# A graph-attention layer: projection of one batch beside each adjacency chunk, and set-up and hand-over put in another order

## What was changed

One batch is projected behind each chunk instead of two behind every second one. VectorE's order in the loop becomes normalisation of a batch three ahead, then in a step's last chunk the taking of the top words, then the rows of this batch, then statistics. The transposition and spreading of scores leave the end of step 7: on TensorE they go into step 8, on VectorE behind the first `list_unit`. At the start the first block of `x` is loaded first; GpSimd's clearing of the whole gather area is gone except for its unused rest, which comes after `ident` and the iotas; `product`, `a_rows` and `spread` lie in other buffers, so that the loads of `a1` and `a2` wait for nothing; two one-row fills are replaced by the value of a whole fill; and statistics and normalisation of the first batches come ahead of the wait for `ident`.

```diff
-HEAD = BLOCKS // 2
+HEAD = BATCHES // CHUNKS
-        product = flat[:, at:at + (KD + 1) * D]...
+        unwritten = flat[:, at:]
+        product = flat_s1[:, 0:(KD + 1) * D]...
+        a_rows = flat_bound[:, 0:2 * D]...
+        spread = flat_bound[:, 2 * D:2 * D + P]...
 # sync
+            load_x(0)
             sp.dma_start(w_ext[:, 0:KD, 0:D], W1...)
-            sp.wait_ge(pool_consts, 1)
             sp.dma_start(a_rows[:, 0, :], a1...)
-            for m in range(3):
+            for m in range(1, 3):
                 load_x(m)
 # gpsimd
-            pool.memset(flat, 0.0).then_inc(pool_consts, 1)
             pool.memset(ident[:, :], 0.0).then_inc(ident_ready, 1)
...
+            pool.memset(unwritten, 0.0)
             pool.memset(weights[:, :, :, :], 0.0).then_inc(pool_consts, 1)
 # scalar
+            def rectify_beside(n):
+                if n + 1 < BATCHES:
+                    rectify(n + 1)
+                if n == 0:
+                    deviations(2)
+                elif n % 2 == 1 and (n + 5) // 2 < BLOCKS:
+                    deviations((n + 5) // 2)
+            rectify(0)
             for k in range(last_step + 1):
                 for c in range(CHUNKS):
                         take_signs(k * CHUNKS + c)
-                    if k < HEAD and c % 2 == 0:
-                        half_step(2 * k + c // 2)
+                    if k < HEAD:
+                        rectify_beside(k * CHUNKS + c)
 # tensor
                         add_signs(k, c, unit_of_step[k])
-                    if k < HEAD and c % 2 == 1:
-                        half_step(2 * k + c // 2)
+                    if k < HEAD:
+                        project(k * CHUNKS + c)
+                        if k * CHUNKS + c + 2 < BATCHES:
+                            turn(k * CHUNKS + c + 2)
+                    if k == HEAD and c == 0:
+                        pe.wait_ge(h_read, BATCHES)
+                        nc.tensor.transpose(s1_turned, s_cols[:, :, 1], ident[:, :])...
+                    if k == HEAD and c == CHUNKS - 1:
+                        spread_s1(0)
-                if k == HEAD - 1:
-                    pe.wait_ge(h_read, BATCHES)
-                    nc.tensor.transpose(s1_turned, s_cols[:, :, 1], ident[:, :])...
-                    spread_s1(0)
 # vector
-            def half_step(m):
-                take_rows(m * BLOCK)
-                if m + 3 < BLOCKS:
-                    take_stats(m + 3)
-                take_rows(m * BLOCK + 1)
-                if m + 2 < BLOCKS:
-                    norm(m + 2)
+            def project_beside(n):
+                if n + 3 < BATCHES:
+                    norm(n + 3)
+                if n % CHUNKS == CHUNKS - 1:
+                    take_top(n // CHUNKS, unit_of_step[n // CHUNKS])
+                take_rows(n)
+                if n % 2 == 0 and n // 2 + 3 < BLOCKS:
+                    take_stats(n // 2 + 3)
-            nc.vector.memset(column_lhs[:, :, :], 0.0)
+            nc.vector.memset(column_lhs[:, :, :], 1.0)
-            for row in (0, 32):
-                nc.vector.memset(column_lhs[row:row + 1, :, :], 1.0)
+            take_stats(0)
+            norm(0)
+            norm(1)
             dve.wait_ge(ident_ready, 2)
...
             if k in number:
                 list_unit(number[k], listing)
+                if k == HEAD - 1:
+                    begin_scores(setup)
```

More of the change, by code:

```diff
@@ L205, in gat_kernel @@
         at += 2 * KD * BATCH * P
[L206 to L210, removed]
+        unwritten = flat[:, at:]
+        flat_s1 = s1_spread[:, :, :, :].rearrange("p q j c -> p (q j c)")
+        product = flat_s1[:, 0:(KD + 1) * D].rearrange("p (k f) -> p k f", k=KD + 1)
+        flat_bound = bound[:, :, :, :].rearrange("p q j c -> p (q j c)")
+        a_rows = flat_bound[:, 0:2 * D].rearrange("p (k f) -> p k f", k=2)
+        spread = flat_bound[:, 2 * D:2 * D + P].rearrange("p (g b) -> p g b", b=BITS)
         ps = ctx.enter_context(nc.psum_tensor("ps", [P, 8, SUB], F32))
@@ L482, in deviations @@
                     .then_inc(std_ready, 1)
-            def half_step(m):
-                for n in range(BLOCK):
-                    rectify(m * BLOCK + n)
-                if m + 2 < BLOCKS:
-                    deviations(m + 2)
+            def rectify_beside(n):
[5 more added lines that the diff above has]
+                    deviations((n + 5) // 2)
             def exponents(t):
@@ L556, in project @@
                 last.then_inc(h_ready, 1)
[L558 to L562, removed]
             def number_columns(k, u):
@@ L627, in _ @@
             pe.wait_ge(ident_ready, 2)
-            for m in range(BLOCK):
+            for m in range(2):
                 turn(m)
@@ L639, in _ @@
                         add_signs(k, c, unit_of_step[k])
-                    if k < HEAD and c % 2 == 1:
-                        half_step(2 * k + c // 2)
+                    if k < HEAD:
[4 more added lines that the diff above has]
+                        pe.wait_ge(h_read, BATCHES)
+                        nc.tensor.transpose(s1_turned, s_cols[:, :, 1], ident[:, :]).then_inc(s1_turned_ready, 1)
+                    if k == HEAD and c == CHUNKS - 1:
+                        spread_s1(0)
                     if c == 0 and k - 2 in number and number[k - 2] < len(units) - 1:
@@ L648, in _ @@
                     turn_slots(len(units) - 1)
-                if k == HEAD - 1:
-                    pe.wait_ge(h_read, BATCHES)
-                    nc.tensor.transpose(s1_turned, s_cols[:, :, 1], ident[:, :]).then_inc(s1_turned_ready, 1)
-                    spread_s1(0)
                 for t in tiles(k + 1):
@@ L675, in norm @@
             def norm(m):
[L676 to L687, removed]
+                of, n = m // BLOCK, m % BLOCK
+                if n == 0:
+                    dve.wait_ge(std_ready, of + 1)
+                    nc.vector.reciprocal(rstd[:, of % 2, :], std[:, of % 2, :]).then_inc(rstd_order, 1)
+                    dve.wait_ge(rstd_order, of + 1)
+                if m >= 2:
+                    dve.wait_ge(turned_ready, m - 1)
+                for i in range(BATCH):
+                    j = n * BATCH + i
+                    last = nc.vector.tensor_scalar(normed[:, n, i, :], x_sb[:, m * BATCH + i, :],
+                                                   mean_var[:, of % 2, j, 0:1], rstd[:, of % 2, j:j + 1],
+                                                   ALU.subtract, ALU.mult)
+                last.then_inc(normed_ready, 1)
             def take_rows(m):
@@ L713, in end_projection, with begin_scores @@
                 nc.vector.tensor_scalar(extremes[:, 1:2], checks[:, 1:2], -1.0, None, ALU.mult).then_inc(extremes_ready, 1)
+            def begin_scores(setup):
                 dve.wait_ge(s1_turned_ready, 1)
@@ L870, in _ @@
                 nc.vector.tensor_copy(scaled[:, t, t * SPAN:(t + 1) * SPAN], column_of[:, :]).then_inc(scaled_ready, 1)
-            dve.wait_ge(pool_consts, 2)
+            dve.wait_ge(pool_consts, 1)
             nc.vector.tensor_copy(column[0:1, :], column_high[0:1, :])
@@ L881, in _ @@
             setup.link(nc.vector.tensor_tensor(bias_ext[:, S1:S1 + 1], bias_ext[:, S1:S1 + 1], b2_col[:, :], ALU.add))
-            take_stats(0)
             take_stats(1)
-            norm(0)
             take_stats(2)
-            norm(1)
-            dve.wait_ge(pool_consts, 3)
+            norm(2)
+            dve.wait_ge(pool_consts, 2)
             listing = Order(dve, list_order, passed)
@@ L894, in _ @@
                 if k < HEAD:
-                    for n in range(2):
-                        half_step(2 * k + n)
-                if k < STEPS:
+                    for c in range(CHUNKS):
+                        project_beside(k * CHUNKS + c)
+                elif k < STEPS:
                     take_top(k, unit_of_step[k])
```

## The computation

```python
def _L0_gnn_ref(inp, adj, W1, b1, a1, a2, b2):
    h = inp @ W1 + b1
    e = jax.nn.leaky_relu((h @ a1)[:, None] + (h @ a2)[None, :] + b2, 0.2)
    attention = jnp.where(adj > 0, e, jnp.float32(-1000000000000.0))
    attention = jax.nn.softmax(attention, axis=1)
    return jax.nn.elu(attention @ h)
h = jnp.maximum(_layernorm(x, axis=-1), 0.0)
x = x + _L0_gnn_ref(h, adj, W1, b1, a1, a2, b2)
```

## Where the time went without the edit

| | |
|---|---|
| median of three runs (lowest, highest) | 991.5 us (990.17, 994.36) |
| the profiled execution: its time, its span | 993.66 us, 991.9 us |
| busy: PE, ACT, POOL, DVE | 69%, 60%, 56%, 52% of the span |
| HBM traffic over the span | 365 GB/s |
| first `take_signs` starts | 30.18 us |
| last wait of the transfer queue for a free buffer ends | about 915 us |
| chain that ended last: `adj` transfers, DVE, PE, ACT | 35%, 20%, 19%, 12% of the span |

### Its profile

The page is one execution under the profiler, slowest core; times in us unless marked ns, Lnnn a source line. Parts: engine busy times, 40 slices in busy tenths (PEclk is TensorE's granted clock), DMA queues, the critical chain, the costliest instruction groups (busy, mean ns, idle before and its releaser), DMA issues.

```text
span 991.9 us, 9897 instructions
## 1 busy us (share of the span) xinstructions
PE 683.3 (69%) x2615; PEld 406.6 (41%) x2654; DVE 516.6 (52%) x1928; ACT 597.8 (60%) x498; POOL 554.1 (56%) x557
## 2 busy tenths in 40 slices
PE   0577777657568676677686877777886876677654
PEld 0454555224334353344442544334453533445343
DVE  6666563812383336513463238374644648677762
ACT  0565566657568666766766667666576666667311
POOL 4111111177727772677447761777777674777762
PEclk9999999879788799777988787879888987988777
DMA  7999988999999999999999999999999999999321
GB/s 228 358 352 347 347 299 288 350 385 392 363 371 372 391 392 382 374 388 373 357 366 393 382 360 355 384 389 365 368 363 373 363 365 345 374 366 357 109 61 47
DMA packets 115336, 337.09 MB, mean 340 GB/s; under 512 B 20084, under 2 KB 37351, under 8 KB 115280
## 3 DMA queue, kind: packets, MB, share of 16 engines
q1 hardware_dynamic: 78928, 277.50, 75.6%
q0 software_dynamic: 27136, 50.57, 15.7%
q10 hardware_dynamic: 9216, 8.39, 2.5%
HBM read 344.85 MB, written 16.81 MB: 365 GB/s over the span
## 4 chain that ended last, share of the span: by engine, by line
DMA 36%; DVE 20%; PE 19%; ACT 12%; issue 7%; POOL 5%; ACTq 0%; POOLq 0%; DVEq 0%
DMA adj_sb<-adj 35%; ACT signs L468 10%; PE ps L623 7%; PE ps L554 6%; DVE slots L765 6%; POOL gathered L451 4%; PE ps L583 4%; DVE winners L750 3%; DVE winners L767 3%; DVE merged L767 3%; PE ps L543 2%; ACT gathered L476 1%; DVE exp_out L832 1%; DMA gathered<-table,index 1%; POOL gathered L427 1%
## 5 line engine op out<-in xcount | busy, mean ns | idle before, releaser
L451 POOL DMA_INDIRECT gathered<-table,index x512 | 518.2, 1012 | 267.4 <-issue 152.3
L468 ACT ACTIVATE signs<-adj_sb,below 128x2048 bf16<-128x2048 int32 x256 | 505.4, 1998 | 174.1 <-DMA adj_sb<-adj 166.0
L583 PE MATMUL ps<-signs,scaled 128*128 128x512 bf16 (+2 forms) x996 | 282.2, 424 | 203.1 <-ACT signs L468 200.5
L623 PE MATMUL ps<-gathered,weights 128*128 128x258 f32 x1024 | 286.0, 442 | 16.1 <-DVE weights L815 13.0
L623 PEld LDWEIGHTS ps<-gathered,weights 128*128 128x128 f32 x1024 | 229.4, 227 | 83.3 <-DVE weights L815 28.9
L583 PEld LDWEIGHTS ps<-signs,scaled 128*128 128x128 bf16 (+2 forms) x1024 | 94.1, 107 | 361.6 <-ACT signs L468 261.9
L750 DVE MAX8 winners<-ps 128x8 f32<-128x128 f32 x512 | 107.6, 283 | 186.2 <-PE ps L583 186.2
L796 DVE TENSOR_TENSOR logits<-s_spread,gathered 128x64 f32<-128x64 f32 x64 | 14.4, 225 | 170.3 <-DMA gathered<-table,index 169.8
L439 POOL DMA_DIRECT2D table<-gathered x32 | 23.5, 735 | 133.8 <-DVE s_cols L698 133.8
L554 PE MATMUL ps<-w_ext,gathered 128*128 128x258 f32 x256 | 62.2, 385 | 10.9 <-ACT gathered L476 9.8
L500 ACT ACTIVATE relu_out<-ps,recip 128x256 f32<-128x256 f32 x64 | 29.9, 467 | 57.6 <-DVE recip L825 57.6
(11 more groups left out here) (90 smaller groups left out, 374.4 us busy)
## 6 DMA issues: line engine op xcount, KB each, us to landing
adj_sb<-adj SPq DMA_DIRECT2D x256, 1024.0 KB, 14.2
table<-gathered POOLq DMA_DIRECT2D x32, 257.0 KB, 7.1
x_sb<-x SPq DMA_DIRECT2D x16, 512.0 KB, 11.4
gathered<-table,index POOLq DMA_INDIRECT x512, 5.7
out<-result ACTq DMA_DIRECT2D x64, 128.0 KB, 6.6
w_ext<-L_gnn_W SPq DMA_DIRECT2D x1, 256.0 KB, 2.7
gathered<-L_gnn_a SPq DMA_DIRECT2D x2, 128.0 KB, 4.2
w_ext<-L_gnn_b SPq DMA_DIRECT2D x1, 128.0 KB, 3.0
```

Of the source, the lines that this page charges most:

```text
L451: pool.indirect_dma_start(out=gathered[:, t % RING, q, 0:ROW], out_offset=None, in_=table, in_offset=bass.IndirectOffsetOnAxis(ap=index[:, ...
L468: nc.scalar.activation(signs[:, n % SIGN_RING, :, :], adj_sb[:, n % ADJ_RING, :, :], ACT.Sign, bias=below[:, :]).then_inc(signs_done, 1)
L583: last = nc.tensor.matmul(sums[k % 2][rows, cols], scaled[:, at, 0:u.groups], signs[:, n % SIGN_RING, t, cols], start=False, stop=(at == u ...
L623: last = nc.tensor.matmul(out_ps[q], weights[:, q, i, :], gathered[:, t % RING, i, :], start=(i == 0), stop=(i == PAIRS - 1))
```

## A guess before measuring

The prediction took the head to be bound by a ring through TensorE, ScalarE and VectorE, not by transfers. Its three terms summed to 18 to 22 us, less a fifth 16.5 us, giving 975 us, range 965 to 985 us.

## Timing with the edit

Run time went down by 1.7%.

The changed kernel takes 977.61 us (median of four runs, 973.40 to 978.46), against 992.93 us for the kernel before on the same chip: a ratio on record of 0.9825, 95% interval 0.9803 to 0.9846, where the two medians alone give 0.985: some 15 to 17 us less. The span of the profiled execution fell from 991.9 to 976.7 us.

The account below looks back on a forecast made before the run.

Parts of the forecast that it names:

- a ring of engines: In the head: TensorE, ScalarE and VectorE, with two batches behind two chunks, bind the stream; sign pairs start 9.05 us apart.
- The term of the loop: In the head: one batch beside each chunk cuts a chunk to 4.2 to 4.3 us, saving 8 us over 32 chunks.
- The term of the start: At the start: the 6.98 us memset leaves the way of ident and a1, a2 loads; first signs some 7 us sooner.
- The term of the hand-over: At the hand-over behind the head: ScalarE's 7.65 us wait for TensorE should go, worth 3 to 7 us.
- The fifth taken off for later interruptions: Behind the head: listing and gathers interrupt the stream later too, so a fifth comes off the 18 to 22 us sum.
- The way to no gain: In the head: denser work lowers the clock to 0.82, a chunk takes 4.5 us again; 990 us if contention eats the start.

## Afterwards

### Why the prediction was right

The main cause: in the kernel before, the second signs of every pair of chunks stood in ScalarE's program behind a rectification whose transposition TensorE made only after projecting twice behind the preceding pair's second signs, a ring of 9.05 us for two chunks. Moving the rectifications, and with them the deviations, behind the second signs of the pair, one line of the old kernel and nothing else, gives 978.62 us against 993.77 us, nearly all that the whole change gives (977.61 against 992.93 us). The whole change breaks the ring by its loop order, which alone gives 983.65 us against 994.21 us, about three fifths of its gain; the new start gives the rest (975.89 us for loop order and start together), and the new hand-over nothing. The one line together with the new start was not timed.

**That the head is bound by a ring of engines and not by its transfers: right.** One turn of the ring in the kernel before, from ScalarE's rows and TensorE's, put in order of time (L468 signs, the first row being the second signs of one pair and, from 116.96 us, the first of the next; L583 packing, L554 projection, L543 transposition, L476 rectification):

```profile
115.07 3.88 ACT L468 ACTIVATE signs<-adj_sb,below 128x2048 bf16<-128x2048 int32 x2
117.11 1.04 PE L583 MATMUL ps<-signs,scaled 128*128 128x512 bf16 x4 [1.90 <-ACT signs L468]
117.99 1.91 PE L554 MATMUL ps<-w_ext,gathered 128*128 128x258 f32 x8
119.73 0.60 PE L543 MATMUL ps<-ident,gathered 128*128 128x128 f32 x4
120.37 0.60 ACT L476 ACTIVATE gathered<-ps 128x512 f32<-128x512 f32 x1 [1.42 <-PE ps L543]
120.98 1.98 PE L554 MATMUL ps<-w_ext,gathered 128*128 128x258 f32 x8 [0.65 <-ACT gathered L476]
122.80 0.60 PE L543 MATMUL ps<-ident,gathered 128*128 128x128 f32 x4
123.44 0.60 ACT L476 ACTIVATE gathered<-ps 128x512 f32<-128x512 f32 x1 [2.47 <-PE ps L543]
...
124.12 3.88 ACT L468 ACTIVATE signs<-adj_sb,below 128x2048 bf16<-128x2048 int32 x2
```

The chain of waits from 24 to 168 us is made of such turns; these are the engines and lines on it in the kernel before and in the changed kernel:

```profile
by line: PE ps L554 38.9%; ACT signs L468 19.8%; PE ps L583 10.7%; PE ps L543 10.4%; ACT gathered L476 7.0%; issue 5.7%; ACT std L481 2.7%; DVE stats L668 1.9%; DVE w_ext L880 1.3%; DVE gathered L877 0.7%; DVE mean_var L672 0.5%; DVE gather
```

```profile
by line: DMA adj_sb<-adj 39.1%; ACT signs L471 15.1%; PE ps L561 12.6%; DVE stats L672 7.4%; PE ps L584 6.0%; DVE gathered L700 4.4%; DVE slots L775 2.9%; issue 2.7%; DVE winners L777 2.7%; SPq L398 2.2%; DVE mean_var L676 1.9%; DVE s_cols 
```

Before, no adj transfer is among its costliest lines; after, adj transfers are 39.1% of it, all from 90 us on. The DMA share near 1.0 in most of the head, which spoke against this, was no proof of saturation: from 36 to 120 us the kernel before moved 349 GB/s at a share of 1.02, and with its one line changed 365 GB/s at 1.03. The Trainium skill, Perfetto Trace Analysis, section "Identifying the Most-Contended Engine", says that occupancy misleads for transfers and that the use of memory bandwidth is to be read instead; the trace agrees, with 349 and 365 GB/s at nearly one share. The Trainium skill, PSUM — Partial Sum Buffer, section "Engine vs sequencer instructions", states that ScalarE's queue is strictly first in, first out; the trace agrees, since from 24 to 168 us ScalarE waited 56.1 us for transpositions and never for a chunk, while the signs stood behind the rectifications.

**The term of the loop, 8 us by 4.2 to 4.3 us a chunk: right in kind, a little small.** With the loop order alone the kernel took 983.65 us, about 10.5 us less. From signs 0 to signs 31 a chunk takes (153.04 - 26.13) / 31 = 4.09 us in the changed kernel, and (168.97 - 30.18) / 31 = 4.48 us before: 3.93 us while a ring still binds, up to about 86 us, then mostly what the transfers need. The new loop has a weak place of its own. ScalarE's order in the changed kernel:

```profile
75.07 0.30 ACT L484 ACTIVATE std<-mean_var,eps_col 128x4 f32<-128x4 f32 x1 [1.62 <-DVE mean_var L676]
75.28 1.99 ACT L471 ACTIVATE signs<-adj_sb,below 128x2048 bf16<-128x2048 int32 x1
```

Every second signs wait behind the deviations of a block whose statistics VectorE has just made, 1.62 us each time, and from 43 to 86 us the chain of waits in the changed kernel runs through them: signs, packing, projection, rows, statistics, deviations, signs. The old kernel with its one line changed has no such wait and runs that stretch faster (7.0 to 7.4 us for two chunks against 7.9 us). That this wait makes the difference is read from the chain; no kernel without it was timed.

**The term of the start, 7 us by the 6.98 us memset: the size came out, the reason only in part.** The first signs come 4.05 us earlier, not 7, for two reasons. Without the memset `ident` comes at 13.00 us instead of 17.45 us, 4.45 us earlier: GpSimd's affine select, which makes it, starts 12.06 us after the end of the memset of `ident`, where it started 9.59 us after it before. And the new loop puts a rectification ahead of the first signs: with the old start put back they start at 31.88 us and not at 30.18 us, so that beside the new loop the new start moves them by 5.75 us. The whole change without the new start took 983.77 us, so the start is worth 6 us or more beside the new loop; beside the old pairs it was worth about 2 us (991.15 against 993.77 us), and the forecast did not tell the two apart.

**The term of the hand-over, 3 to 7 us: wrong, it is nothing.** The step that failed was reading ScalarE's 7.65 us of waiting for TensorE behind the head as time that would come back. Beside the new loop and start that wait is gone with the old hand-over too: with that put back alone ScalarE waits for chunks only, and the kernel took 975.89 us, against 977.61 us with the new one. In the old kernel with its one line changed it shrinks to 4.45 us. Nor did the wait cost the kernel before anything that lasted: the changed kernel, which has no such wait, was 15.9 us ahead of it at the last signs of the head and 15.1 us at the last signs of all. Without the new loop the new place moves the wait rather than removing it, since TensorE then stands 12.30 us behind VectorE's first list; with start and hand-over but without the loop order the kernel took 994.39 us against 994.21 us.

**The fifth taken off for later interruptions: not seen.** By 200 us the changed kernel has moved 5.9 MB more, worth 16 us at the 373 GB/s of the rest, and the span is 15.2 us shorter. That the fifth, some 4 us, stood where the hand-over's 3 to 7 us were missing is luck, and so 16.5 us of gain were foretold and 15.3 us measured between the medians.

**The way to no gain, a lower clock in denser work that lifts a chunk to 4.5 us again: its condition hardly came about.** In the changed kernel's head the granted clock stayed at 1.00 but for 0.86 from 108 to 120 us, where the stream moved 358 GB/s, against 352 and 359 GB/s in the 12 us on either side. The mean of 0.83 from 120 to 200 us comes from behind the head: 1.00 to 156 us, then 0.77, 0.52 and 0.74, means over stretches at the two levels, 2.4 and 1.2 GHz. There the stream moved 362 to 392 GB/s, and ScalarE waited for chunks. What a fall throughout the head would have cost no run shows.

### What to carry to other kernels

Where several engines pass small work round beside a stream, write down, for each engine, which operation stands ahead of the one that feeds the stream and what that waits for; an in-order engine should do the stream's work first and the late arrivals behind it. Judge a starving stream by GB/s against a stretch that is known to be bound by transfers, not by the occupancy of the transfer engines. Take one wait away in the old order before a whole loop is rebuilt: here one line (978.62 us) did more than a new loop order on all engines (983.65 us), and the removal of a wait that is only the shadow of another bound brought nothing.

### What the runs showed of the hardware

In windows of 12 us the transfer engines show a share of 1.01 to 1.05 at anything from 329 GB/s (1.01, kernel before, 48 to 60 us) to 401 GB/s (1.02, whole change without the new start, 168 to 180 us), so that the share alone doesn't tell whether more would fit. GpSimd's first affine select started at 17.45 us behind a memset that ended at 7.85 us, and at 13.00 us behind one that ended at 0.94 us, with nothing else shown to wait for; in the eight traces it started at 16.70 to 18.01 us with the long memset ahead and at 11.72 to 13.00 us without it. Its start depends only in part on what is queued ahead of it; what fills the gap was not tried.
